# Linear attention in 64 tiles: smaller state blocks, the residual added on GpSimd, features by a maximum, rope's exchanged half in one operation

**Profile.** One profiled execution on the slowest core, in us unless ns is written; L12 is line 12 of the kernel. 1 busy time (PEld: TensorE's weight loads), 2 busy tenths in 40 slices (PEclk: granted clock), 3 DMA queues, 4 the chain that ended last, 5 costly groups with the idle time before them and its releaser, 6 DMA issues.

```text
span 982.3 us, 37927 instructions
## 1 busy us (share of the span) xinstructions
PE 896.7 (91%) x14920; PEld 785.3 (80%) x14920; DVE 708.9 (72%) x1760; ACT 568.3 (58%) x1358; POOL 292.7 (30%) x344
## 2 busy tenths in 40 slices
PE   4889889888888898889789999999999999999996
PEld 2777777777777777777667899999999999999996
DVE  4898889989888988989766765555555555555554
ACT  3776777777777777777655556333333333444442
POOL 3464556556556555556350000000000000000000
PEclk9999999999999999999999999999999999999999
DMA  6311111111111111110039890111111111111101
GB/s 179 81 42 33 32 43 32 32 43 32 32 43 32 32 43 32 32 43 21 4 98 231 220 223 23 43 43 43 59 48 43 43 43 43 43 43 43 44 22 43
DMA packets 35337, 56.53 MB, mean 58 GB/s; under 512 B 3684, under 2 KB 28900, under 8 KB 35300
## 3 DMA queue, kind: packets, MB, share of 16 engines
q1 hardware_dynamic: 35300, 56.02, 19.9%
HBM read 39.22 MB, written 8.39 MB: 48 GB/s over the span
## 4 chain that ended last, share of the span: by engine, by line
issue 56%; DVE 26%; PE 13%; DVEq 3%; DMA 0%; POOL 0%; ACT 0%; SPq 0%; POOLq 0%
DVE scores_sb L656 7%; PE psum L816 5%; DVE scratch L581 5%; PE psum L865 4%; DVE q_norm L687 3%; DVE state_sb L596 2%; DVE stream L643 2%; PE psum L858 2%; DVE den L680 2%; PE psum L871 2%; DVE q_norm L678 1%; DVE den_inv L685 1%; DVE den_max L683 1%; DVE scratch L577 1%; DVEq L577 1%
## 5 line engine op out<-in xcount | busy, mean ns | idle before, releaser
L530 ACT ACTIVATE split_store<-psum 128x512 fp32r<-128x512 f32 x128 | 76.8, 600 | 209.2 <-PE psum L816 209.0
L816 PE MATMUL psum<-wqkv_hl,split_store 128*128 128x512 f32 (+1 forms) x768 | 171.8, 360 | 19.1 <-DVE wqkv_hl L563 9.1
L816 PE MATMUL psum<-w_hl,split_store 128*128 128x256 f32 x1536 | 187.9, 284 | 0.0
L816 PEld LDWEIGHTS psum<-w_hl,split_store 128*128 128x128 f32 x1536 | 185.2, 192 | 0.1
L816 PE MATMUL psum<-wqkv_hl,w_hl 128*128 128x512 f32 x768 | 181.7, 395 | 0.0
L816 PEld LDWEIGHTS psum<-wqkv_hl,w_hl 128*128 128x128 f32 x768 | 143.2, 188 | 33.3
L816 PEld LDWEIGHTS psum<-wqkv_hl,split_store 128*128 128x128 f32 x768 | 120.5, 194 | 38.8 <-issue 16.4
L373 POOL TENSOR_TENSOR rstd<-var,exponent 128x4 f32<-128x4 f32 x16 | 16.1, 1009 | 447.2 <-DVE var L635 447.2
L786 DVE TENSOR_TENSOR split_store<-scratch,split_store 128x512 fp32r<-128x512 f32 x128 | 88.6, 692 | 67.6 <-ACT scratch L534 67.5
L995 PE MATMUL psum<-split_store 128*128 128x256 f32 (+1 forms) x576 | 93.5, 324 | 4.0 <-DVE split_store L722 2.3
L995 PEld LDWEIGHTS psum<-split_store 128*128 128x128 f32 x576 | 82.4, 192 | 14.9 <-DVE split_store L722 5.6
(11 more groups left out here) (96 smaller groups left out, 1506.6 us busy)
## 6 DMA issues: line engine op xcount, KB each, us to landing
slot<-factors SPq DMA_DIRECT2D x64, 320.0 KB, 4.7
xT_in<-xT SPq DMA_DIRECT2D x64, 128.0 KB, 2.0
stream<-x SPq DMA_DIRECT2D x64, 128.0 KB, 2.1
scratch<-stream SPq DMA_DIRECT2D x16, 512.0 KB, 2.9
out<-stream SPq DMA_DIRECT2D x16, 512.0 KB, 2.9
slot<-w_qkv SPq DMA_DIRECT2D x2, 384.0 KB, 3.8
slot<-w_out SPq DMA_DIRECT2D x1, 256.0 KB, 4.4
const_sb<-consts SPq DMA_DIRECT2D x1, 161.0 KB, 4.4
```

What stands on the lines that cost most here:

```text
L530: copy(hT_hl[:, 0, f, :], bank[f % RING], ACT.Gelu_apprx_tanh)
L816: product = mm(to, left[a], right[b], start=start and first and i == 0, stop=(last and i == 2) or not start, skip_group_check=not start)
```

**Starting point.**

| what | value |
|---|---|
| median of 3 runs | 986.04 us |
| the profiled execution, its time and span | 984.18 us, span 982.3 us |
| busy in the span: PE / DVE / ACT / POOL | 896.7 / 708.9 / 568.3 / 292.7 us |
| busy between 30 and 470 us (attention): PE / DVE / ACT / POOL | 390.71 / 391.81 / 330.59 / 243.69 us of 440 |
| granted TensorE clock there, share of full speed | 1.00 |

**Reference program.**

```python
q, k, v = split(x @ w_qkv)                      # 8 x 1024 tokens, 16 heads of 16
q = elu(rope(q) * SCALE) + 1; k = elu(rope(k) * SCALE) + 1   # SCALE = 16 ** -0.25
# causal linear attention, per head:
#   kv_t = kv_(t-1) + k_t v_t^T ; ks_t = ks_(t-1) + k_t
#   out_t = (q_t . kv_t) / max(q_t . ks_t, 1e-6)
x = layernorm(x + out @ w_out)
W1, W2 = softmax-weighted sums of 32 selected low-rank products each
x = layernorm(x + gelu(x @ W1) @ W2)
```

**Change tried.** Five things are done in the attention stage. The state is kept in SBUF as blocks of 32 rows by 32 columns (64 columns for two blocks of partitions) instead of 256 columns mostly zeros, and TensorE reads it with 32-row operands. ACT copies the projected output out of PSUM, GpSimd adds the residual, and DVE takes the statistics one tile later. The feature elu(x)+1 is computed as max(x+1, min(exp x, 1)): GpSimd computes x+1 into its own buffer beside ACT's exponential, where ACT computed a relu first. Rope's two half-width products with the sine become one with a reversed axis. The maximum of the denominator with 1e-6 becomes a minimum of its reciprocal with 1e6 inside the multiplication. TensorE also reads the old state before it adds the first half to the new one.

```diff
-        feat_exp = roped
+        feat_exp = sb("feat_exp", [P, 2 * DIM])
-        state_sb = sb("state_sb", [P, 2, 2, KT, P])
+        state_sb = sb("state_sb", [P, 2, 2, KT, PAIR])
+        y_sb = sb("y_sb", [P, DIM])
# GpSimd
+            def add_one(n):
+                pool.wait_ge(zeroed, 3)
+                pool.wait_ge(roped_ready, n + 1)
+                nc.gpsimd.tensor_scalar(feat_linear, roped, 1.0, None, ALU.add).then_inc(linear_done, 1)
+            def add_y(n, p, loads):
+                pool.wait_ge(s_res[p], 16 * loads)
+                pool.wait_ge(y_used, n + 1)
+                row = flat(stream[:, bass.ds(n, 1), :])
+                nc.gpsimd.tensor_tensor(row, y_sb[:], row, ALU.add).then_inc(y_added, 1)
             def step(t, u, number, i):
                 if before(t, TILES - 1):
                     rope_sum(t + 1)
+                    add_one(t + 1)
...
                 if before(t, TILES):
                     sum_q(t, parity)
+                if at(t, 2):
+                    add_y(t - 2, parity, number - 1)
# ScalarE
-                copy(feat_relu, roped, ACT.Relu).then_inc(relu_done, 1)
-                act.wait_ge(relu_done, n + 1)
-                copy(feat_exp, roped, ACT.Exp).then_inc(exp_done, 1)
+                copy(feat_exp[:], roped, ACT.Exp).then_inc(exp_done, 1)
+            def move_y(n):
+                act.wait_ge(y_ready, n + 1)
+                if at(n, 1):
+                    act.wait_ge(y_added, n)
+                copy(y_sb[:], b_y[:, 0:DIM], ACT.Copy).then_inc(y_used, 1)
...
                     copy(qT_heads[:, :, 1, :], q, ACT.Copy, scale=const("odd")).then_inc(qT_ready, 1)
+                if at(t, 2):
+                    move_y(t - 2)
                 if before(t, TILES - 1):
                     split_k(t + 1, 1 - parity)
# VectorE
-                for a, b in ((0, half), (half, 0)):
-                    sin = rope_tab[:, bass.ds(position, 1), HD + a:HD + a + half].broadcast_to([P, 2 * HEADS, half])
-                    last = nc.vector.tensor_tensor(rope_sin.rearrange("p (h c) -> p h c", c=HD)[:, :, a:a + half],
-                                                   qk[:, :, b:b + half], sin, ALU.mult)
+                sin = rope_tab[:, bass.ds(position, 1), HD:2 * HD].broadcast_to([P, 2 * HEADS, HD])
+                swapped = b_qk.rearrange("p (h a c) -> p h a c", a=2, c=HD // 2)[:, :, ::-1, :]
+                nc.vector.tensor_tensor(rope_sin.rearrange("p (h a c) -> p h a c", a=2, c=HD // 2), swapped,
+                                        sin.rearrange("p h (a c) -> p h a c", a=2), ALU.mult).then_inc(qk_used, 1)
-                nc.vector.scalar_tensor_tensor(out=feat[:, p, :], in0=feat_exp, scalar=1.0, in1=feat_relu,
-                                               op0=ALU.min, op1=ALU.add).then_inc(feat_ready, 1)
+                nc.vector.scalar_tensor_tensor(out=feat[:, p, :], in0=feat_exp[:], scalar=1.0, in1=feat_linear,
+                                               op0=ALU.min, op1=ALU.max).then_inc(feat_ready, 1)
             def mask_state(p, which):
                 return nc.vector.tensor_tensor(
-                    state_sb[:, p, which].rearrange("p k (r n) -> p k r n", r=4), pairs, mask, ALU.mult)
+                    state_sb[:, p, which], b_state.rearrange("p (k n) -> p k n", k=KT),
+                    const("head_mask").unsqueeze(1).broadcast_to([P, KT, PAIR]), ALU.mult)
-            def layer_norm1(n, p, loads):
-                nc.vector.tensor_tensor(row, b_y[:, 0:DIM], row, ALU.add).then_inc(y_used, 1)
-                fence(y_used, n + 1)
-                nc.vector.bn_stats(flat(stats1[:, bass.ds(n, 1), :]), row).then_inc(stats1_ready, 1)
+            def layer_norm1(n):
+                dve.wait_ge(y_added, n + 1)
+                nc.vector.bn_stats(flat(stats1[:, bass.ds(n, 1), :]), flat(stream[:, bass.ds(n, 1), :])).then_inc(stats1_ready, 1)
-                if at(t, 2):
-                    layer_norm1(t - 2, parity, number - 1)
+                if at(t, 3):
+                    layer_norm1(t - 3)
-                nc.vector.tensor_scalar(den_max[:], den[:], DEN_MIN, None, ALU.max).then_inc(den_max_done, 1)
-                nc.vector.reciprocal(den_inv[:], den_max[:]).then_inc(den_inv_done, 1)
+                nc.vector.reciprocal(den_inv[:], den[:]).then_inc(den_inv_done, 1)
-                nc.vector.tensor_tensor(q_norm[:].rearrange("p (h c) -> p h c", c=HD),
-                                        feat[:, parity, 0:DIM].rearrange("p (h c) -> p h c", c=HD),
-                                        den_inv[:].unsqueeze(2).broadcast_to([P, HEADS, HD]), ALU.mult).then_inc(qnorm_ready, 1)
+                nc.vector.scalar_tensor_tensor(out=q_norm[:].rearrange("p (h c) -> p h c", c=HD),
+                                               in0=den_inv[:].unsqueeze(2).broadcast_to([P, HEADS, HD]), scalar=1.0 / DEN_MIN,
+                                               in1=feat[:, parity, 0:DIM].rearrange("p (h c) -> p h c", c=HD),
+                                               op0=ALU.min, op1=ALU.mult).then_inc(qnorm_ready, 1)
# TensorE
-                            mm(b_o[r * PAIR:(r + 1) * PAIR, column:column + HALF],
-                               state_sb[:, parity, half, k, r * PAIR:(r + 1) * PAIR],
-                               qT[:, parity, k, half * HALF:(half + 1) * HALF], start=(half == 0 and k == 0), stop=False,
+                            mm(b_o[rows, column:column + HALF], state_sb[rows, parity, half, k, :],
+                               qT[rows, parity, k, half * HALF:(half + 1) * HALF], start=(half == 0 and k == 0), stop=False,
                     add_keys(1, parity)
+                if at(t, 1):
+                    pe.wait_ge(s_const, 16)
+                    pe.wait_ge(qT_summed, t)
+                    if at(t, 2):
+                        pe.wait_ge(o_used, t - 1)
+                    from_state(1 - parity)
+                if before(t, TILES):
                     pe.wait_ge(v_used, t + 1)
                     add_to_state(0, parity)
                 if at(t, 1):
-                    pe.wait_ge(qT_summed, t)
-                    if at(t, 2):
-                        pe.wait_ge(o_used, t - 1)
-                    from_state(1 - parity)
                     pe.wait_ge(v_spread, t)
                     pe.wait_ge(scores_masked, 2 * t)
                     from_scores(1 - parity)
```

**Outcome.** Run time went up by 7.3%.

The changed kernel takes 1056.64 us (median of four runs, 1054.86 to 1057.09) against 985.65 us before: the ratio is 1.073, 95% interval 1.0708 to 1.0751. It is 71 us slower where 38 us less were forecast.

What follows compares the result with a forecast made beforehand. VectorE and TensorE's loop was taken to bound attention's 64 tiles: about 1.15 us saved less 0.45 us for the state read, net about 0.65, taken as 0.6; 64 x 0.6 = 38, 986 - 38 = 948 us, 8 in 10 between 928 and 967.

Steps and rivals of the forecast that it cites:

- VectorE and TensorE would go on setting the tile: Attention stage: the two take turns in a loop, 7.32 us a tile; what leaves VectorE ahead of its wait shortens it.
- a GpSimd chain through x+1 and the features: Residual add, rope sum, x+1, features, key split set the tile: 7.4 us or more, 992 us; slower had 0.05.
- GpSimd's work, 6.3 us a tile: Attention stage: GpSimd's load with both additions, priced as two-operand operations of their width; close to the new period.
- The price of x+1: On GpSimd: assumed to cost as much as a two-operand operation of its width; the 512-column rope sum takes 1297 ns.
- The saving on VectorE: Attention stage: about 1.15 us a tile off VectorE, net about 0.65 us, taken as 0.6 us.
- rope's single operation: VectorE's rope in the attention stage: the single operation was said to gain little.
- The masks: VectorE's two state masks, 418 ns each, shrink to 64 columns: 0.2 us less each, 0.4 us for two.
- the maximum's 0.21 us: The separate maximum on VectorE, 214 ns a tile, goes.
- the state read, put ahead of the state add: On TensorE: costs 0.45 us a tile, added to VectorE's wait for the second state mask, 0.46 us before.
- the residual add's 0.57 us off VectorE: The residual add and its fence, 416 and 154 ns a tile, leave VectorE.
- the residual add's 0.74 us on GpSimd: GpSimd takes over the residual add, assumed to cost as much as a two-operand operation of its width.
- the later stages keep their time: The stages behind attention were said to be untouched by the change.

**Why the prediction was wrong.**

- **The main cause.** The change was forecast to save 0.6 us a tile and cost 1.09 us, because GpSimd's two new operations stand in its program order ahead of a result that TensorE's output projection waits for. With x+1 (1.49 us) alone moved behind that result, the low half of the attention output, and nothing else altered, the kernel takes 985.87 us in place of 1056.64: the 71 us are that order. Before, the low half was done 1.23 us ahead of its use. The change put x+1 (1.46 us to the next start), the residual add (0.69 us) and ScalarE's copy of the projected output (0.26 us) into the path; 2.41 less 1.23 us of slack is 1.18 us, near the 1.09 measured (the slack of 1.23 us is that of one tile; the median over the stage is 1.1 us). TensorE's transposes of q stand behind the projection, ScalarE's copies behind those, and the key split and all of GpSimd's work behind the copies, so the delay comes round again each tile as a loop of 8.49 us. That the reorder gives back just the loss and no more is chance: in the reordered kernel another loop through GpSimd (rope sum, low half, x+1, features, key copy, key split, q sum, residual add) takes 7.36 us, about the tile of the kernel before.
- **The step that failed: that VectorE and TensorE would go on setting the tile.** The prediction named a GpSimd chain through x+1 and the features as the way to the other side, at 7.4 us a tile, and gave 5% to a slower kernel. Such a loop exists, and takes 7.36 us in the reordered kernel; the one that set 8.49 us runs another way, through the low half of the attention output, TensorE's output projection and transposes and ScalarE's copies, and the prediction had no such path. It added up GpSimd's work, 6.3 us a tile, and compared that with the new period. The work was not the limit: GpSimd stood idle for 1.65 us of every 8.5, and after the reorder it did the same work in 7.35 us. What had to be followed was who waits for each GpSimd result, and what stands ahead of it in program order.
- **The price of x+1 was taken as that of a two-operand operation of its width.** It took 1489 ns, the two-operand rope sum of the same width 1293 ns: 0.2 us too low, a small part. The Trainium skill's page "GPSIMD Engine Reference", section "Engine selection", says that a GpSimd operation with one input runs roughly at line rate; this trace doesn't agree, 1489 ns with one input against 1293 ns with two.
- **The saving on VectorE was also too large.** The prediction's own terms add up to 1.18 us saved and 0.73 us net, which it rounded down to 1.15 and 0.65. With both additions off GpSimd, so that the smaller state blocks, rope's single operation, the dropped maximum and TensorE's new order are left, the kernel took 989.44 us, ratio 1.0067 to the kernel before. The masks did fall by 0.2 us each and the maximum's 0.21 us did go, but VectorE's second mask then waits 1.14 us in place of 0.46, 0.68 us more: the state read, put ahead of the state add, takes 0.58 us there (the prediction had 0.45), and what VectorE saves in normalising q only brings it to that wait earlier, since TensorE's transposes of q no longer wait for it. Putting TensorE's order back as well gave 972.11 us, ratio 0.988: the order costs 17 us there, and the remaining parts are worth 13 us, not the 39 us that 0.4 us for the masks and 0.21 us for the maximum would make over 64 tiles. The traces show where the rest went, in mean times from start to start on VectorE between 100 and 400 us: the maximum's going saves 0.26 us a tile, the first mask 0.20 and rope 0.05, but the second mask only 0.04, because rope starts hardly sooner behind it. Against this, q's normalisation takes 0.15 us more, as it meets GpSimd's split of x sooner (734 ns in the mean, 581 ns before the change), and the wait for the key sums ahead of it 0.13 us more. Together that is an estimate of 0.27 us a tile; 0.24 us was measured (7.39 to 7.15). What the residual add's 0.57 us off VectorE would be worth stays open: every run that takes it off VectorE puts it on GpSimd.
- **Rivals.** TensorE's new order is not what made the change slow: restored alone in the changed kernel, it left 1061.35 us. Nor is it GpSimd's load, the 32-row reads of the state or the features' stretching beside GpSimd (680 to 1142 ns): all are still there in the reordered kernel at 985.87 us. GpSimd's split of x did stretch with the change, from 743 to 1182 ns, and went back to 731 ns with the reorder; but GpSimd stands idle for 1.65 us right behind it, so it isn't in the loop. Taking x+1 off GpSimd, with a relu on ScalarE in its place, gave 984.05 us, taking the residual add off it 1012.55 us; either edit shortens the loop, and x+1 weighs more.
- **What was right.** The durations of the masks, the residual add's 0.74 us on GpSimd, and that the later stages keep their time: from the last tile's reciprocal to the end it is 492 us before and 495 us after.

**What to carry to other kernels.**

When work moves to an engine that has time, count not only its busy share but what stands behind the new operation in that engine's program order, and how much slack the result has that another engine waits for; here 1.23 us of slack was spent and the rest came round as a loop. Put a new operation behind the results that others are waiting for: that one line was worth 71 us. In a loop over four engines no engine need be full, and what looks like the busiest engine's saving can lie beside the path of another one.

**What the runs showed of the hardware that had not been expected.**

In the changed kernel GpSimd's one-operand add of 512 columns took 1489 ns (1488 to 1495 over 64), longer than its two-operand add of the same width, 1293 ns.

Operations of VectorE with both inputs in SBUF and two-operand operations of GpSimd delay each other when they overlap. In the changed kernel the features began at 270.52, while GpSimd's low half ran until 271.11, and took 1.13 us where 0.68 us is usual; GpSimd's split of x, started at 271.07, took 1.18 where 0.74 is usual. By the Trainium skill's page "SBUF — State Buffer", section "Who interferes with whom", a VectorE instruction with two inputs in SBUF contends with a GpSimd instruction that reads SBUF, and the pair of ports that they share is an exclusive lock. These rows agree: the features end 0.54 us after GpSimd's operation does, and GpSimd's next one ends 0.60 us after the features.

How long VectorE stands still can be estimated from q's normalisation, which takes 0.42 us when nothing meets it. In the kernel before it began 0.07 to 0.36 us after the start of GpSimd's split of x in half of the tiles, and took 0.94 to 0.65 us: each time it ended some 0.60 + 0.42 us after that start, so it was held for 0.60 us of the split's 0.74. Beside the one-operand add it is held for less. In the reordered kernel it began 0.02 to 0.41 us after the start of x+1 in most tiles and took 0.87 to 0.48 us, so that it ended 0.47 + 0.42 us after that start, though x+1 lasts 1.49 us:

```profile
275.65 1.49 POOL L319 TENSOR_SCALAR scratch<-scratch 128x512 f32<-128x512 f32 x1
275.71 0.84 DVE L702 SCALAR_TENSOR_TENSOR q_norm<-den_inv,feat 128x256 f32<-128x256 f32 x1
```

In the changed kernel it mostly began 0.75 us or more after the start of x+1 and took 0.42 to 0.43 us. Why VectorE is held for so small a part of x+1 is not shown.
